# A drain of GpSimd in front of each gather, and gathers that read their row numbers from the table itself

### What does this kernel compute?

```python
def gt_layer(x, src, dst, ntype, etype, Wk, Wq, Wv, Wa, pri, Watt, Wmsg, skip, g, b):
    n = x.shape[0]
    k = typed_linear(x, ntype, Wk).reshape(n, H, HS)
    q = typed_linear(x, ntype, Wq).reshape(n, H, HS)
    v = typed_linear(x, ntype, Wv).reshape(n, H, HS)
    k_j, q_i, v_j = (k[src], q[dst], v[src])
    kw = rel_apply(k_j, etype, Watt)
    a = (kw * q_i).sum(-1) * pri[:, etype].T / SQRT_D
    amax = jax.ops.segment_max(a, dst, num_segments=n)
    ex = jnp.exp(a - amax[dst])
    den = jax.ops.segment_sum(ex, dst, num_segments=n)
    alpha = ex / (den[dst] + 1e-16)
    m = rel_apply(v_j, etype, Wmsg)
    agg = jax.ops.segment_sum(alpha[..., None] * m, dst, num_segments=n)
    ...

    for l in range(L):
        emb = gt_layer(emb, src, dst, ntype, etype, Wk[l], Wq[l], Wv[l], Wa[l], pri[l], Watt[l], Wmsg[l], skip[l], ln_g[l], ln_b[l])
    return emb @ Wff + bff
```

### What does the change do?

The two buffers of copied row numbers are dropped, with the copies and the waits for them. Each gather takes its row numbers from the table of keys. In front of every gather but the first of a layer stands a drain of GpSimd.

```diff
-        ids = [sb(f"ids{u}", [P, U * G], I32) for u in range(2)]
...
-                def number(b):
-
-                    g_.tensor_copy(ids[b // U % 2][:, :], tab["key"][:, FIRST[b]:FIRST[b] + U * G]).then_inc(s["ids"], 1)
-
                 def batch(b):
                     for g in range(SIZES[b]):
                         if g % FOUR == 0 and b >= U:
                             pool.wait_ge(s["sums"], GROUP[b - U] + g // FOUR + 1)
-                        if g == min(EARLY, SIZES[b] - 1) and b % U == U - 1 and b + 1 < BATCHES:
-                            number(b + 1)
-                        if g == 0 and b % U == 0:
-                            pool.wait_ge(s["ids"], b // U + 1)
-                        at = FIRST[b] - FIRST[b // U * U] + g
+                        at = FIRST[b] + g
+                        if at > 0:
+                            g_.drain()
                         g_.indirect_dma_start(out=rows[b % U][:, g, :], out_offset=None, in_=scratch["kv"][:, :],
-                                              in_offset=bass.IndirectOffsetOnAxis(ap=ids[b // U % 2][:, at:at + 1], axis=0)).then_inc(rows_in[2 * (b % U) + (g >= EARLY)], 16)
-
-                number(0)
+                                              in_offset=bass.IndirectOffsetOnAxis(ap=tab["key"][:, at:at + 1], axis=0)).then_inc(rows_in[2 * (b % U) + (g >= EARLY)], 16)
+
                 over(batch, 0)
```

### What did one profiled run look like?

One profiled execution on the slowest core, in us unless ns is written; L12 is line 12 of the kernel. 1 busy time (PEld: TensorE's weight loads), 2 busy tenths in 40 slices (PEclk: granted clock), 3 DMA queues, 4 the chain that ended last, 5 costly groups with the idle time before them and its releaser, 6 DMA issues. The chain is left out here.

```text
span 3523.4 us, 53679 instructions
## 1 busy us (share of the span) xinstructions
PE 2025.5 (57%) x12612; PEld 1775.7 (50%) x12612; DVE 2156.7 (61%) x5513; ACT 1536.4 (44%) x5159; POOL 1966.3 (56%) x2072
## 2 busy tenths in 40 slices
PE   1576626555565566566566626665655656555556
PEld 1454415555555555555454425555555555555444
DVE  6576526666666666666555626666666666666577
ACT  0025504444444444444555614444444444444554
POOL 4315545566666666666255554666666666666266
PEclk7569857777777777777677867677777777777655
DMA  5316645554555545455245544455555555545311
GB/s 124 75 77 277 267 140 145 143 147 147 148 149 148 148 148 148 147 149 150 68 192 203 214 150 138 145 150 148 149 146 147 148 145 150 147 147 148 104 62 34
DMA packets 396315, 512.23 MB, mean 145 GB/s; under 512 B 75449, under 2 KB 311419, under 8 KB 383508
## 3 DMA queue, kind: packets, MB, share of 16 engines
q0 software_dynamic: 102144, 327.28, 29.6%
q1 hardware_dynamic: 284760, 179.79, 17.4%
q10 hardware_dynamic: 9104, 1.86, 0.3%
HBM read 383.54 MB, written 142.96 MB: 149 GB/s over the span
## 5 line engine op out<-in xcount | busy, mean ns | idle before, releaser
L1243 POOL DMA_INDIRECT g_rows<-node_kv,g_ids x1568 | 1490.1, 950 | 942.2 <-issue 409.4
L1499 PE MATMUL g_ps_q<-g_qw,g_hot_t 128*128 128x128 f32 x3136 | 633.9, 374 | 89.0 <-issue 33.1
L1499 PEld LDWEIGHTS g_ps_q<-g_qw,g_hot_t 128*128 128x128 f32 x3136 | 589.0, 283 | 97.5 <-issue 33.8
L1415 ACT ACTIVATE acc<-g_ps_sum 128x127 f32 x1568 | 413.7, 264 | 507.7 <-DVE g_gained L1348 349.9
L1419 ACT ACTIVATE acc<-acc,g_gained,g_scale x1568 | 601.0, 383 | 24.4 <-issue 22.8
L1480 PE MATMUL g_ps_sum<-g_hot,g_rows 128*128 128x128 f32 x3136 | 557.0, 332 | 21.6 <-issue 14.1
L1480 PEld LDWEIGHTS g_ps_sum<-g_hot,g_rows 128*128 128x128 f32 x3136 | 514.1, 246 | 35.0 <-issue 19.6
L1270 DVE TENSOR_TENSOR g_rows<-g_rows,g_ps_q 128x512 f32<-128x512 f32 x448 | 274.2, 613 | 338.0 <-remote 216.7
L1488 PE MATMUL g_ps_hot<-ident,g_hot_t 128*128 128x128 f32 x1568 | 302.1, 318 | 152.7 <-ACT g_hot L1424 136.2
L1539 PE MATMUL g_ps_b<-g_share,head_of_feature 8*128 8x28 f32 x224 | 67.4, 388 | 447.6 <-issue 279.1
L1488 PEld LDWEIGHTS g_ps_hot<-ident,g_hot_t 128*128 128x128 f32 x1568 | 228.7, 169 | 168.2 <-ACT g_hot L1424 147.1
(11 more groups left out here) (243 smaller groups left out, 3095.2 us busy)
## 6 DMA issues: line engine op xcount, KB each, us to landing
g_qw<-node_q SPq DMA_DIRECT2D x1568, 64.0 KB
g_rank_row<-edge_rank SPq DMA_DIRECT2D x112, 448.0 KB
g_rows<-node_kv,g_ids POOLq DMA_INDIRECT x1568
node_agg<-n_agg SPq DMA_DIRECT2D x24, 256.0 KB, 2.7
node_rows<-node_x SPq DMA_DIRECT2D x2, 1792.0 KB
node_q<-l_blank_q SPq DMA_DIRECT2D x1, 3200.0 KB
node_q<-n_q_sb,node_slot POOLq DMA_INDIRECT x112
node_kv<-n_kv,node_id POOLq DMA_INDIRECT x112
```

The costliest lines, as they stand in the source:

```text
L1243: g_.indirect_dma_start(out=rows[b % U][:, g, :], out_offset=None, in_=scratch["kv"][:, :], in_offset=bass.IndirectOffsetOnAxis(ap=ids[b / ...
L1415: a.activation(acc[:, bass.ds(w + 1, P - 1)], ps_sum[q % 2][:, n, 1:P], ACT.Copy).then_inc(s["copied"], 1)
L1499: ins = t.matmul(ps_q[q % 2][:, n, :], hot_t[b % 2][:, g, :], qw[b % 2][:, g, :], start=True, stop=True)
```

### How fast was the old version?

| what | value |
|---|---|
| median of three runs | 3526.78 us (3515.67 to 3532.82) |
| the profiled execution's own time, and its span | 3525.15 us, 3523.4 us |
| busy, share of the span: VectorE, TensorE matmul, GpSimd, ScalarE | 61%, 57%, 56%, 44% |
| the gathers of rows, all 1,568: busy, idle just before them | 1490.1 us, 942.2 us |
| DMA queue of the gathers and scatters: share of 16 engines' time | 29.6% |
| mean granted clock of TensorE, as a share of full speed | 0.715 |

### What happened to the run time?

The edit cost 92.1% of the run time.

The changed kernel takes 6773.04 us (median of ten runs, 6765.21 to 6778.71) against 3526.47 us before (ten runs of that kernel too): 1.921 times as long, 95% interval 1.9187 to 1.9234. That is 3247 us more.

What follows compares the result with a forecast made beforehand. The prediction held that GpSimd doesn't set the edge stage's round, as it waits for TensorE's sums to free the row buffer. Copies and drains summed to about 0 on the path, a few us at the edges: 3531 us, range 3500 to 3640.

Steps and rivals of the forecast that it cites:

- Reading the row numbers from the table and dropping the copies: GpSimd, edge stage: one small copy fewer in three batches, run inside GpSimd's waits, worth nothing on the path.
- VectorE's 338.0 us of waiting ahead of its products: Edge stage: gathered rows come early, so this waiting should mostly end with something other than a gather.
- 3.6 us spare in each batch of 14 gathers: GpSimd, edge stage: gathers fill 17.5 of a 21.14 us round; the rest, 0.26 us per gather, waits for TensorE's sums.
- the prediction's strongest case for slower: Edge stage: drains of 0.35 us make GpSimd set a 22.4 us round, 141 us lost, 3668 us; slower overall 0.31.
- the price of a drain: GpSimd, before gathers: 0.05 to 0.2 us for each of 1,566 drains, 0.7 to 2.8 us a batch, under the spare.
- the end of the batch's last gather: Edge stage: last gather ends at 1541.05, the product taking late rows comes at about 1547.8, so rows come early.

### Why was the prediction wrong?

**The main cause.** A drain of GpSimd waits until the gather in flight has landed, and then 0.70 us pass before the next gather starts. With the drains taken out and all else of the change kept, the kernel took 3530.95 us, 1.0015 times the kernel before (0.9998 to 1.0031); with them it takes 6773.04. In the changed kernel 1,564 of 1,566 drains end 72 to 79 ns after the landing of the gather before, and with a second drain put right behind each one, the second takes 53 ns in place of some 3,040.

**What held.** Reading the row numbers from the table and dropping the copies were forecast to be worth nothing, and together they are (ratio 1.0015). VectorE's 338.0 us of waiting ahead of its products were said to end mostly with something other than a gather: gathers ended 31.7 us of them. GpSimd was said to have 3.6 us spare in each batch of 14 gathers: with one drain in a batch, which puts 2.82 us into GpSimd's row, the kernel took 3503.75 us, not more than before. The form of the prediction's strongest case for slower was right too: once the drains exceed what is spare, GpSimd sets the round of a batch, at 14 times the distance of two gathers.

**The step that failed** is the price of a drain: "The gather that follows another already begins after a gap of 0.30 us, with nothing overlapping, so a drain should find the engine almost empty; I expect 0.05 to 0.2 us each". No row of the trace stood behind these two figures. The drain's price is 3.53 - 1.25 = 2.28 us, over ten times that: 14 x 2.28 = 31.9 us a batch, where 0.7 to 2.8 us were set against the 3.6 us spare. The rows of GpSimd show nothing overlapping, true, but a gather's row, 0.95 us long, is only the issuing of a transfer: in the changed kernel the rows land 2.76 us after its start. With a gather every 1.25 us, that is about two on the way at a time. The trace of the kernel before bears it out: counted from the packets of the gathers' queue, 1,348 of its 1,568 gathers start while one or two earlier ones still move data, and the last packet of a gather ends 2.55 us after its start (median), against 2.41 us in the changed kernel, where each has the queue to itself. That overlap was what the kernel lived on, and it stands in no row of the engine. The drain empties it, each time.

The Trainium skill's page "DMA: Bandwidth & Descriptors", section "Anatomy of one DMA — SWDGE (gpsimd) path", gives a DMA issued by GpSimd a fixed part of about 2.0 us, most of it completion, and bytes / 436e3 on top. For a gather of 128 rows of 1 KB that is an estimate of 2.3 us by that page; this case's trace has 2.76 us from the gather's start to its landing, and the measurement decides. The Trainium skill's page "Perfetto Trace Analysis", section "Sequencer-only Instruction (DRAIN, etc)", has such an instruction reported from the moment its semaphores are met to its end on the sequencer. The trace fits that: the drain's row begins 0.22 us before that of the gather it waits for, so its 3.04 us hold the wait for the gather.

The same reading of a gather's row stands where the prediction takes the end of the batch's last gather, at 1541.05, as the coming of its rows. By the 2.76 us they land at about 1542.9, an estimate; their product was put at about 1547.8, so there nothing hung on it.

The trace of the kernel before also had a drain of GpSimd to read a price from (duration min/median/max in ns, first and last start):

```profile
L493 POOLq DRAIN  x1: 4632/4632/4632, 130.7 to 130.7; - x1
```

It stands at the end of the stage that makes the tables, behind 56 gathers for whose landing GpSimd has just waited: the last landing in the trace is at 130.36, the drain's start at 130.73. So 4.63 us went by with none of GpSimd's own transfers on the way (SyncE's ran before, during and after it), and a drain can cost more than the wait for a landing. The same drain takes 4.63 us in all six traces. What sets that time is open, as no run varied it. It takes nothing from the main cause: behind a single gather only 0.07 us are left after the landing.

**The sum with the right price.** 14 gathers at the median of 3.53 us are 49.4 us a batch. The mean distance in the trace is 3.67, as one landing in twenty takes over 4.0 us, which makes 51.3 us; before, a batch took 1242.4 / 56 = 22.2. So 112 x (51.3 - 22.2) = 3259 us, against 3247 measured; both distances are read from the traces, so this shows that the spacing of the gathers holds all of the loss, and is no forecast. The prediction's strongest case for slower, a drain that waits for more than the gather's row shows and so lets GpSimd set the round, had the mechanism, but it put the drain at 0.35 us and came to 3668 us; 2.28 us was not thought of.

**How the loss splits.** With each drain replaced by a wait on the semaphore of the gather before, the kernel took 6173.05 us. So 2647 us come with taking the gathers one landing at a time, and 600 us are the later start of the gather behind a drain (0.77 us after the landing, of which 0.70 after the drain's end; with the semaphore 0.26, medians). The landing took 2.76 us in both, so the drain does not delay the transfer. The slower clock of TensorE (mean granted 0.617 after, 0.715 before) is no cause: its spreading matmuls went from 374 to 416 ns, but TensorE idles 2009 us in front of them, waiting for VectorE, which waits for rows; with the drains taken out the clock was 0.713 again.

### What carries over to other kernels?

An engine's row for a DMA is the issue alone: before a drain, or any wait, goes between transfers, set the time to landing against the distance of two issues, since their ratio (here 2.76 to 1.25) is the overlap that will be lost. A drain that must be had belongs where the engine waits in any case, or once in many transfers: one in 14 cost nothing here, one in front of each nearly doubled the time. And where idle time is put down to "issue" after a change that added instructions of the sequencer, ask for their lines, as the lists of busy time leave them out. The same question, put to the trace before the change, shows what such an instruction has cost there already: here 4.63 us, once.

### What did the runs show of the hardware?

- A drain of GpSimd behind one indirect gather of 128 KB took 3.04 us and ended 0.07 us after the gather's landing; right behind another drain it took 0.05 us. Whether it also waits for other kinds of GpSimd's DMA was not tried. Transfers of SyncE ran beside it throughout and did not move its end off the gather's landing.
- Behind more DMAs a drain ended later: 0.61 us after the last landing with 14 gathers since the drain before, and 4.63 us after its own start behind 56 gathers that had all landed before it started. Why is not known.
- A gather starts 0.70 us after a drain has ended, 0.26 us after the landing when it waits for that by semaphore (medians), and 0.30 us after the end of a gather's row with neither.
- Gathers issued behind a semaphore's wait and gathers issued behind a drain land alike, 2.76 us after their start at the median.
